# Local attention: the high part of a tile between the exponentials, the low part ahead of a rotation, the keys ahead of the values' products

**Profile.** The page is one execution under the profiler, slowest core; times in us unless marked ns, Lnnn a source line. Parts: engine busy times, 40 slices in busy tenths (PEclk is TensorE's granted clock), DMA queues, the critical chain, the costliest instruction groups (busy, mean ns, idle before and its releaser), DMA issues.

```text
span 1530.0 us, 44446 instructions
## 1 busy us (share of the span) xinstructions
PE 1448.6 (95%) x15904; PEld 1184.4 (77%) x15904; DVE 1330.8 (87%) x3294; ACT 1224.8 (80%) x3857; POOL 1022.9 (67%) x1013
## 2 busy tenths in 40 slices
PE   5999996999999999999889989999999999998997
PEld 3777774788888888888778867888888888876886
DVE  4787776999999999999868779999999999995776
ACT  3667664889999999999844468999999999996886
POOL 4344345888888888888522178888888888881555
PEclk9999998999999999999999999999999999998999
DMA  5100000112222222222121112222222222211222
GB/s 161 29 1 1 1 5 6 41 45 45 45 45 45 45 45 59 45 45 45 36 60 41 28 28 53 45 46 45 45 45 45 57 48 45 45 44 28 46 74 70
DMA packets 125817, 66.09 MB, mean 43 GB/s; under 512 B 89460, under 2 KB 108832, under 8 KB 125600
## 3 DMA queue, kind: packets, MB, share of 16 engines
q1 hardware_dynamic: 125600, 63.24, 17.9%
HBM read 8.92 MB, written 4.19 MB: 9 GB/s over the span
## 4 chain that ended last, share of the span: by engine, by line
DVE 40%; PE 39%; issue 12%; ACT 7%; POOL 1%; ACTq 0%; POOLq 0%; DVEq 0%
DVE wnegmax L987 11%; DVE sums L961 10%; DVE region L971 10%; PE PS L1202 7%; PE PS L1461 5%; PE PS L1204 5%; ACT region L601 5%; PE PS L1203 5%; PE PS L1270 5%; PE PS L1240 4%; DVE region L982 3%; PE PS L1255 2%; PE PS L1223 2%; DVE hT_lo L953 2%; DVE ys L1005 2%
## 5 line engine op out<-in xcount | busy, mean ns | idle before, releaser
L459 POOL TENSOR_TENSOR rr<-ss,half_neg 128x16 f32<-128x16 f32 x128 | 372.9, 2913 | 144.2 <-DVE region L982 143.1
L618 ACT ACTIVATE region<-PS,wnegmax 128x128 f32<-128x128 f32 x1024 | 367.0, 393 | 1.1 <-DVE wnegmax L987 1.1
L437 POOL TENSOR_TENSOR region<-region 128x512 f32<-128x512 f32 x256 | 323.2, 1283 | 21.6 <-DVE region L1105 16.4
L971 DVE TENSOR_TENSOR region<-PS,tab 128x1024 f32<-128x1024 f32 x254 | 310.2, 1221 | 23.2 <-ACT region L601 9.4
L618 ACT ACTIVATION_READ_ACCUMULATOR region<-PS,wnegmax 128x1 f32 x1024 | 237.9, 232 | 0.0
L1202 PE MATMUL PS<-w_qkv_hi,hT_hi 128*128 128x512 f32 x384 | 177.3, 462 | 24.5 <-DVE hT_lo L953 14.0
L601 ACT ACTIVATE region<-PS 128x512 f32<-128x512 f32 x254 | 152.7, 602 | 46.0 <-PE PS L1204 45.6
L998 DVE TENSOR_TENSOR region<-region,PS 128x512 f32<-128x512 f32 x256 | 175.8, 687 | 8.8
L987 DVE TENSOR_REDUCE wnegmax<-PS 128x4 f32<-128x512 f32 x256 | 174.5, 682 | 4.5 <-PE PS L1379 4.5
L1339 PE MATMUL PS<-ident,region 128*128 128x128 f32 x1024 | 154.6, 274 | 6.8 <-DVE region L998 5.0
L633 ACT ACTIVATE region<-PS 128x512 f32<-128x512 f32 x256 | 155.9, 610 | 5.4 <-PE PS L1339 5.4
(11 more groups left out here) (142 smaller groups left out, 3257.9 us busy)
## 6 DMA issues: line engine op xcount, KB each, us to landing
region<-region SPq DMA_DIRECT2D x254, 128.0 KB, 2.3
xs<-in_L_attn_x SPq DMA_DIRECT2D x8, 512.0 KB, 4.0
region<-ys SPq DMA_DIRECT2D x128, 32.0 KB, 1.7
region<-ys SPq DMA_DIRECT2D x32, 128.0 KB
out<-ys SPq DMA_DIRECT2D x16, 256.0 KB, 2.4
region<-ys SPq DMA_DIRECT2D x128, 28.0 KB, 1.8
region<-ys SPq DMA_DIRECT2D x32, 112.0 KB
region<-ys SPq DMA_DIRECT2D x128, 3.8 KB, 2.0
```

Of the source, the lines that this page charges most:

```text
L437: return pool.tensor_tensor(halves(rsum[:, s * INNER:(s + 1) * INNER]), halves(terms[:, s, 0, :]), halves(terms[:, s, 1, :])[:, :, ::-1, : ...
L459: pool.tensor_tensor(rr[:], ss[:, t % 2, :], half_neg[:], ALU.pow).then_inc(S["rr_ok"], 1)
L618: last = A(wprob[:, r, g, :], bank(3 + r, P, g * P), ACT.Exp, bias=wnegmax[:, h:h + 1], accum_out=wrowsum[:, u, 4 * r + g:4 * r + g + 1])
L971: V.tensor_tensor(terms[:, s].rearrange("p a (h d) -> p a h d", d=DH), bank(s).rearrange("p (h d) -> p h d", d=DH).unsqueeze(1).broadcast_ ...
```

**Old kernel.**

| what | us |
|---|---|
| median of 3 runs (lowest, highest) | 1530.47 (1528.55, 1531.31) |
| the profiled execution, its span | 1531.77, 1530.0 |
| PE, DVE, ACT, POOL busy over the span | 1448.6, 1330.8, 1224.8, 1022.9 |
| stretch 395 to 690 of local attention: PE, DVE, ACT, POOL busy of 295.00 | 291.62, 286.65, 273.98, 248.14 |
| one slot in it: from one key rotation (L971) on VectorE to the next, 500.78 to 508.42 | 7.64 |

**Reference program.**

```
h = shift_token(x)                      # half of the columns come from the row before
q, k, v = split(h @ wqkv)               # 128 -> 3 x 512
q, k = l2norm(q) * qs, l2norm(k) * ksc  # by head
q, k = rotary_xpos(q, k)
sim = q_window @ [k_window_before, k_window].T, masked
x = x + (softmax(sim) @ [v_window_before, v_window]) @ wo
```

**Patch.** ScalarE makes the high part of tile t+2 after two of the first four exponentials, not after all four. VectorE makes the low part at the head of its slot, ahead of the rotation of the queries. TensorE projects the keys of tile t+2 ahead of the values' products of tile t-2. No wait and no instruction is added or removed.

```diff
-                def exps(t, r):
+                def exps(t, r, heads=range(HEADS // 2)):
                     G, u = l * TILES + t, t % 2
                     act.wait_ge(S["mx_ok"], 2 * G + r + 1)
-                    for g in range(HEADS // 2):
+                    for g in heads:
                         h = 2 * g + r
                         last = A(wprob[:, r, g, :], bank(3 + r, P, g * P), ACT.Exp, bias=wnegmax[:, h:h + 1],
                                  accum_out=wrowsum[:, u, 4 * r + g:4 * r + g + 1])
-                    last.then_inc(S["probs"], 1)
+                    if g == HEADS // 2 - 1:
+                        last.then_inc(S["probs"], 1)
...
                     if here(t - 1):
-                        exps(t - 1, 0)
+                        exps(t - 1, 0, range(0, 2))
                     if here(t + 2) and l + t + 2:
                         h_evac(t + 2)
+                    if here(t - 1):
+                        exps(t - 1, 0, range(2, HEADS // 2))
                     if here(t - 1):
                         exps(t - 1, 1)
...
                 def slot(t):
+                    if here(t + 1) and l + t + 1 and not (l and t == 0):
+                        h_low(t + 1)
                     if here(t) and not (l and t == 0):
                         rotate(t, 0)
                     if t == TILES - 1:
                         group_stats(0, 0)
-                    if here(t + 1) and l + t + 1 and not (l and t == 0):
-                        h_low(t + 1)
...
                     if here(t):
                         qkv(t, 2)
                         turn_q(t)
+                    if here(t + 2):
+                        qkv(t + 2, 1)
                     if here(t - 2):
                         values(t - 2)
                     if t == TILES + 1:
                         up(0, (2,))
                     if here(t + 2):
-                        qkv(t + 2, 1)
                         qkv(t + 2, 0)
```

**Outcome.** Change in run time: +3.0%.

The kernel with the change takes 1576.41 us (median of 5 runs, 1574.53 to 1578.16) against 1531.31 us before (1528.55 to 1531.66): a ratio of 1.0298, 95% interval 1.0287 to 1.0308. It is 45.1 us slower.

A forecast was written before the change was run, and what follows sets the result against it. The prediction took a serial path from the values' projection through high part, low part and keys to stall TensorE: 0.37 us a tile over 124 tiles adds 46 us, giving 1576 us, between 1554 and 1590.

The forecast's parts named there:

- The main cause: Local attention: the keys, moved right behind the turned queries, make TensorE stall for 0.35 us or more a tile.
- The stall of ScalarE: High part of tile t+2 waits for the values' projection of tile t; starts about 505.2, hardly before today's 505.37.
- the early turn behind two exponentials: On ScalarE, asking for the high part after two exponentials instead of four was said to buy nothing.
- The start of the keys: TensorE: high part 0.29, low part 0.28 and signals about 0.1 us in series, so keys start at about 505.85.
- The loss per tile: Start of the turned probabilities moves from 508.23 to 508.6, so 0.37 us a tile lost.
- one more exposed weight load: TensorE, on the way from keys to turned probabilities: 0.1 us for a second exposed weight load.
- the slot lengthens by the loss in full: TensorE is closed up to the next projection of values, so the loop lengthens by all of the 0.37 us.
- The number of tiles: 124 tiles of local attention each lose the same, together 46 us.
- The strongest way to the other side: High part early enough that TensorE never stalls; VectorE alone sets 7.45 us a tile, 1507 us; faster by over 0.2%: 0.1.
- The gain of 0.19 us a tile: VectorE: low part ahead of the rotation, so the keys' square no longer holds the key rotation; at most 0.19 us.
- The wait of 0.23 us a tile: TensorE's only wait before the change, for the low part ahead of the key projection: 0.23 us a tile.

**Why the prediction was right, and which of its sizes were not.**

Each tile's transposed input is split into a high part, which ScalarE copies out, and a low part, the rest, which VectorE makes; TensorE projects keys, queries and values from both, in three passes each, and only two tiles' parts fit in the buffers. The prediction said: the high part of tile t+2 can't be made before the projection of tile t's values has read the same buffer; from there high part, low part and keys are in series; with the keys moved up into the place right behind the turned queries, TensorE stalls, and the slot gets longer by 0.37 us, 46 us in all. The kernel went from 1531.31 to 1576.41 us.

The main cause stands as forecast, and it is shown: TensorE asks for the keys before both parts can be there, and its products stand idle for 0.32 us in each slot. The whole change with four buffers for the high and low part instead of two, so that the wait for that projection falls away, took 1514.86 us where the change as made took 1576.41. The kernel before with the same four buffers took 1530.78 against 1530.41 with two, which is no change; so it is the keys' new place together with the two buffers that costs. With the keys' move undone and the rest kept, the kernel took 1530.92 us; with the keys' move alone, 1631.9.

The steps, one by one:

- The stall of ScalarE. Forecast: the high part, asked for after two exponentials, starts about 0.5 us after the last pass of the values' projection begins, hardly earlier than before. The trace shows 0.49 us, with ScalarE idle for 0.41 ahead of it. This held. That the early turn behind two exponentials buys next to nothing held too, in the steady slots and with two buffers: before the change the high part started 0.64 us after that pass.
- The start of the keys. Forecast: 1.12 us after the start of that pass (504.73 to 505.85). Measured: 1.14 (523.24 to 524.38). This held.
- The loss per tile. Forecast: 0.37 us. Measured: 0.42, from 3.50 to 3.92 us between the last pass of the values' projection and the turned probabilities. This term was too small: 0.02 us lay in the start of the keys and 0.03 in the stretch from keys to turned probabilities, 2.78 us against the 2.75 that were summed. The sum had 0.1 us for one more exposed weight load, for which it named no row; what the products took beyond their 1.50 and 1.15 us came to 0.13. That the slot lengthens by the loss in full held: 7.64 to 8.06 is 0.42 as well.
- The number of tiles. Forecast: all 124 tiles lose the same. That step missed. At the head of each layer, where the pipeline fills, the kernel after is faster; the likely reason, which no run isolates, is that VectorE and TensorE are not yet closed there, so that the earlier high and low parts help. The starts of the high parts in the timeline, first of the kernel before and then of the kernel after:

```profile
253.74 0.26 ACT L594 ACTIVATE hT_hi<-PS 128x128 fp32r<-128x128 f32 x1
...
265.20 0.28 ACT L594 ACTIVATE hT_hi<-PS 128x128 fp32r<-128x128 f32 x1 [1.52 <-PE PS L1204]
...
275.32 0.30 ACT L594 ACTIVATE hT_hi<-PS 128x128 fp32r<-128x128 f32 x1
...
282.62 0.29 ACT L594 ACTIVATE hT_hi<-PS 128x128 fp32r<-128x128 f32 x1
```

```profile
254.86 0.26 ACT L594 ACTIVATE hT_hi<-PS 128x128 fp32r<-128x128 f32 x1
...
265.92 0.28 ACT L594 ACTIVATE hT_hi<-PS 128x128 fp32r<-128x128 f32 x1 [2.25 <-PE PS L1207]
...
272.93 0.28 ACT L594 ACTIVATE hT_hi<-PS 128x128 fp32r<-128x128 f32 x1
...
280.79 0.28 ACT L594 ACTIVATE hT_hi<-PS 128x128 fp32r<-128x128 f32 x1 [0.33 <-PE PS L1207]
```

  From the first to the fourth it is 28.88 us before and 25.93 after, 2.95 gained; at the head of the second layer the first five take 32.69 and 30.60, 2.09 gained. With the keys' move undone this gain is there too (25.62 us for the first four), with the keys' move alone little of it (28.05), so it comes mostly with the parts on ScalarE and VectorE. The other 117 steps between high parts lose about 0.42 us each, 49 us. 49 - 5 = 44 us is nearly the whole difference of the profiled spans (1530.0 to 1574.6), and that the forecast of 46 came so close is in part luck: a term too small met a count too large.
- The strongest way to the other side. Forecast: without a stall VectorE alone sets the slot, 7.45 us, and the kernel takes 1507 us. Four buffers removed the stall, and the kernel came to 7.55 us a slot and 1514.86 us: TensorE sets the slot, busy for 295.00 of 295 us, while VectorE is busy for 290.17. The gain of 0.19 us a tile, given as a bound, was 0.09. What was overlooked stood in the trace before. The wait of 0.23 us a tile that the prediction gave as TensorE's is on the row of its weight loads; TensorE's products were idle for only 3.4 of 295 us there (291.62 busy), some 0.09 us a slot, and a new order of the same products had little more than that to take. Over the 117 steady steps this gain makes 11 of the 15.6 us; most of the rest lies at the heads of the layers (24.94 us for the first four high parts, against 28.88).

The gap in TensorE came back in every slot, of nearly the same length (0.31 and 0.32 us in successive slots). The Trainium skill, "Perfetto Trace Analysis", section "Optimization Strategy", says that such a regular bubble on the engine that ought to be full can mean too few buffers for the next tile. The runs here agree: 0.32 us of idle time a slot with two buffers, and with four TensorE closed. It was a hint and no proof: the small gap in the kernel before came back in every slot as well, and four buffers alone left that kernel's time as it was (1530.78 us).

**What to carry to other kernels.**

Before an instruction is moved up, look at what releases its output's buffer: a copy into one of two buffers can't start before the last reader of the tile two back has ended, however early its turn comes. Then look at what stands between that release and the consumer on the busiest engine: the values' products were 1.15 us of cover for a hand-over through two engines, and moving the consumer ahead of them uncovered it. Another pair of buffers took the wait away and turned a loss of 45 us into a gain of 15.6; and in the steady slots of this kernel the bound of that gain was the idle time of the engine that closed next (0.09 us a slot on TensorE), not of the one that was relieved.

**What the runs showed of the hardware.**

Idle time on the row of weight loads is not idle time of TensorE's products, whose ends are modelled in these records. Ahead of the values' products the weight loads waited 0.36 us a slot in the kernel after; with four buffers they waited as long, as this wait from 395 to 690 us of that kernel shows (total, times, longest), and yet the products filled the whole stretch (295.00 of 295):

```profile
PEld PS L1359 <- issue: 14.2, 39, 0.4
```

A hand-over from TensorE by way of ScalarE and VectorE and back cost 1.14 us from the start of the last pass to the start of the next projection, of which the two small instructions (0.28 and 0.29 us) are half.
